# Scores and values by key group, fused dots and wide stack loads in a two-layer attention and expert kernel

### What is the reference?

```python
x = L0_attn_x                                    # (4, 256, 256)
xn = _layernorm(x)
s = attention0(xn)      # 32 query heads of 8, 8 key/value groups; softmax(q k^T / sqrt(8)) v, then @ wo
# experts, per token and for each of 8 heads (t = token):
h = silu(xn @ W_up.T + b_up) @ W_down.T + b_down            # 128 wide
# two top-8 searches over 45 keys, the 8 best of their 64 pair sums -> indices, scores sc
z = silu(einsum('btd,bthkd->bthk', h, down_embed[indices]) * softmax(sc))
out = einsum('bthk,bthkd->btd', z, up_embed[indices])       # 256 wide
x = x + s * silu(out)
xn = _layernorm(x)
s = attention1(xn)      # 16 query heads of 16, 4 key/value groups, causal with ALiBi slopes, then @ Wo + bo
g = silu(int8_quantised_linear(xn))
y = x + s * g
```

### Which lines change?

The stack loads become six transfers for each batch and layer: one per part of the queries, which is broadcast over its pairs, and one per part for the keys (eighteen or sixteen before). Layer 0's stack rows 72 to 124 are cleared once and its three rows of ones move to rows 125 to 127, so its matmuls contract over 125 and 128 rows. The scores by key are computed for two query heads of one key group in one matmul of 512 columns (layer 0), and for four heads and 128 queries (layer 1). Layer 1 works in 12 units per batch instead of 16 heads, with one slope matmul per unit. The products with the values take two units at a time, and their accumulator is held as two times 256 columns. The dots are eight multiply-and-sum instructions instead of one multiply and one reduction. Biases are added by one broadcast matmul. All four order lists are new; their text is left out here.

```diff
-MAX_AT = (STACK0, SLOPES + SLOPE_ROWS)
+MAX_AT = (P - PARTS, SLOPES + SLOPE_ROWS)
+CLEARED_FROM = 64
+UNITS = (H0, QUADS[1] * 3)
+IN_HALF = ((H0 // 2, H0 // 2), (QUADS[1], 2 * QUADS[1]))
+AT_ONCE = 2
+PRODUCTS = tuple(n // AT_ONCE for n in UNITS)
+FIRST_HALF = tuple(n // AT_ONCE for n, _ in IN_HALF)
-RING, PROBS, SCORES, TURNS, OUT_HELD = 4, 4, 3, 3, 2
+RING, PROBS, SCORES, TURNS = 4, 4, 3, 3
...
+def pair_of(n):
+    return n // 4, n % 4 // 2, n % 2
+def quad_of(n):
+    if n < QUADS[1]:
+        return n, 0, 0
+    k = n - QUADS[1]
+    return 2 * (k // 4) + k % 2, 1, k % 4 // 2
+def block_of(layer, a):
+    n, first = (sum(1 for p, _ in PAIRS[layer] if p in of) for of in ((a,), range(a)))
+    return slice(WIDTH[layer] * first, WIDTH[layer] * (first + n)), n
...
             def load_stack(layer, b):
                 hd = WIDTH[layer]
                 sp.wait_ge(stored[layer], STORED * (b + 1))
-                wait_from(sp, scores_ready[layer], HEADS[layer] * b)
-                for n, (a, c) in enumerate(PAIRS[layer]):
-                    r = slice(hd * n, hd * (n + 1))
-                    sp.dma_start(stackk[layer][r, :, :], scratchk[layer][c].rearrange("(d g) t -> d g t", d=hd))\
+                if layer == 0 and b == 0:
+                    sp.wait_ge(cleared, 1)
+                wait_from(sp, scores_ready[layer], UNITS[layer] * b)
+                for a in range(PARTS):
+                    r, n = block_of(layer, a)
+                    src = scratchq[layer][a].rearrange("(d h) c t -> d (h c t)", d=hd)
+                    dst = stackq[layer][r, :, :].rearrange("r h t -> r (h t)")
+                    sp.dma_start(dst, src.unsqueeze(1).broadcast_to([hd, n, src.shape[1]]))\
                         .then_inc(stack_in[layer], 16)
-                    sp.dma_start(stackq[layer][r, :, :], scratchq[layer][a].rearrange("(d h) c t -> d (h c) t", d=hd))\
+                    src = scratchk[layer][0:n].rearrange("c (d g) t -> d c (g t)", d=hd)
+                    sp.dma_start(stackk[layer][r, :, :].rearrange("r g t -> r (g t)"), src)\
                         .then_inc(stack_in[layer], 16)
...
+            nc.gpsimd.memset(stackk[0][CLEARED_FROM:P, :, :], 0.0)
+            nc.gpsimd.memset(stackq[0][CLEARED_FROM:P, :, :], 0.0).then_inc(cleared, 1)
+            pool.wait_ge(cleared, 1)
             nc.gpsimd.memset(full(v0), 0.0)
             nc.gpsimd.memset(full(v1), 0.0).then_inc(cleared, 1)
-            pool.wait_ge(cleared, 1)
+            pool.wait_ge(cleared, 2)
...
             def max0(b, m):
                 if m == 0:
                     pe.wait_ge(stack_in[0], STACK_IN[0] * (b + 1))
-                ps, r = bank("max0", H0 * b + m), slice(0, STACK0)
+                ps, r = bank("max0", H0 * b + m), slice(0, MAX_AT[0])
                 for t in range(TT):
                     ins = mm(ps[:, t * S:(t + 1) * S], stackq[0][r, m, t * P:(t + 1) * P], stackk[0][r, m // QUAD, :],
                              start=True, stop=True)
...
-                ps, r = bank("max1", H1 * b + m), slice(0, MAX_AT[1])
-                for t in range(TT):
-                    q, at, width = slice(t * P, (t + 1) * P), t * P, (t + 1) * P
-                    mm(ps[:, at:at + width], stackq[1][:, m, q], stackk[1][:, m % KV1, 0:width], start=True, stop=False)
-                    mm(ps[:, at:at + width], slopeq[r, m, q], slopek[r, 0:width], start=False, stop=False)
-                    ins = mm(ps[:, at + width - P:at + width], full(identb), full(maskb), start=False, stop=True)
+                u, tq, tk = quad_of(m)
+                ps, q, k = bank("max1", UNITS[1] * b + m), slice(tq * P, (tq + 1) * P), slice(tk * P, (tk + 1) * P)
+                each = ps[:, :].rearrange("p (j k) -> p j k", k=P)
+                mm(each, slopek[:, 0, q], slopeq[:, QUAD * u:QUAD * (u + 1), k], start=True, stop=False)
+                for j in range(QUAD):
+                    ins = mm(ps[:, j * P:(j + 1) * P], stackq[1][:, QUAD * u + j, q], stackk[1][:, u, k], start=False,
+                             stop=tq != tk and j == QUAD - 1)
+                if tq == tk:
+                    ins = mm(each, full(identb), maskb[:, :].unsqueeze(1).broadcast_to([P, QUAD, P]), start=False, stop=True)
                 ins.then_inc(filled["max1"], 1)
...
-                a, r = score_bank(0, H0 * b + m), slice(0, MAX_AT[0] + PARTS)
-                for kc in range(TT):
-                    ins = mm(scores[:, a, kc * S:(kc + 1) * S], stackk[0][r, m // QUAD, kc * P:(kc + 1) * P], stackq[0][r, m, :],
-                             start=True, stop=True)
-                ins.then_inc(scores_ready[0], 1)
+                u, kc, pair = pair_of(m)
+                hd = QUAD * u + 2 * pair
+                mm(scores[:, score_bank(0, UNITS[0] * b + m), :], stackk[0][:, u, kc * P:(kc + 1) * P], stackq[0][:, hd:hd + 2, :],
+                   start=True, stop=True).then_inc(scores_ready[0], 1)
 
             def sc1(b, m):
                 if m == 0:
                     pe.wait_ge(nmax_in[1], 16 * (b + 1))
-                a, r = score_bank(1, H1 * b + m), slice(0, MAX_AT[1] + PARTS)
-                for kc in range(TT):
-                    k, at, q, width = slice(kc * P, (kc + 1) * P), kc * S, slice(kc * P, S), S - kc * P
-                    mm(scores[:, a, at:at + width], stackk[1][:, m % KV1, k], stackq[1][:, m, q], start=True, stop=False)
-                    mm(scores[:, a, at:at + width], slopek[r, k], slopeq[r, m, q], start=False, stop=False)
-                    ins = mm(scores[:, a, at:at + P], full(identb), full(maskT), start=False, stop=True)
+                u, tq, tk = quad_of(m)
+                q, k, hd = slice(tq * P, (tq + 1) * P), slice(tk * P, (tk + 1) * P), slice(QUAD * u, QUAD * (u + 1))
+                to = scores[:, score_bank(1, UNITS[1] * b + m), :].rearrange("p (j q) -> p j q", q=P)
+                mm(to, slopek[:, 1, k], slopeq[:, hd, q], start=True, stop=False)
+                ins = mm(to, stackk[1][:, u, k], stackq[1][:, hd, q], start=False, stop=tq != tk)
+                if tq == tk:
+                    ins = mm(to, full(identb), maskT[:, :].unsqueeze(1).broadcast_to([P, QUAD, P]), start=False, stop=True)
                 ins.then_inc(scores_ready[1], 1)
 
-            def values_wait(layer, b, u):
-
-                if u % (QUADS[layer] // 2) == 0:
-                    half = 2 * u // QUADS[layer]
-                    earlier = handed[("pv0", "pv1")[layer], b, 0]
-                    if OUT_HELD < OUT_BLOCKS and half == 1:
-                        pe.wait_ge(ctx_in[layer], 2 * b + 1)
-                    elif earlier:
-                        pe.wait_ge(ctx_in[int(earlier[0][2])], 2 * earlier[1] + (2 if OUT_HELD < OUT_BLOCKS else half + 1))
-                pe.wait_ge(exp_done[layer], HEADS[layer] * b + QUAD * (u + 1))
-
-            def pv0(b, u):
-                if u == 0:
+            def values_wait(layer, b, n):
+
+                earlier = handed[("pv0", "pv1")[layer], b, 0]
+                if n == FIRST_HALF[layer]:
+                    pe.wait_ge(ctx_in[layer], 2 * b + 1)
+                elif n == 0 and earlier:
+                    pe.wait_ge(ctx_in[int(earlier[0][2])], 2 * earlier[1] + 2)
+                pe.wait_ge(exp_done[layer], UNITS[layer] * b + AT_ONCE * (n + 1))
+
+            def pv0(b, n):
+                if n == 0:
                     pe.wait_ge(drained["qkv0"], 2 * (b + 1))
-                values_wait(0, b, u)
-                blk, second = u // 2, u % 2
-                lead = WIN * u + (0 if second else LEAD)
-                for kc in range(TT):
-                    for j in range(QUAD):
-                        slot = nth[0, H0 * b + QUAD * u + j] % PROBS
-                        ins = mm(outs[WIN * j:WIN * (j + 1), blk % OUT_HELD, :], v0[:, kc, lead:lead + WIN], probs[:, slot, kc * S:(kc + 1) * S],
-                                 start=(not second and kc == 0), stop=(second == 1 and kc == TT - 1))
+                values_wait(0, b, n)
+                for i in range(AT_ONCE):
+                    u, kc, pair = pair_of(AT_ONCE * n + i)
+                    second = u % QUAD // 2
+                    strip, lead = 2 * (u % 2) + pair, WIN * u + (0 if second else LEAD)
+                    ins = mm(outs[WIN * strip:WIN * (strip + 1), :], v0[:, kc, lead:lead + WIN],
+                             probs[:, nth[0, UNITS[0] * b + AT_ONCE * n + i] % PROBS, :],
+                             start=(not second and kc == 0), stop=(second == 1 and kc == TT - 1))
                 ins.then_inc(pv_done[0], 1)
 
-            def pv1(b, u):
-                if u == 0:
+            def pv1(b, n):
+                if n == 0:
                     pe.wait_ge(drained["qkv1"], 2 * (b + 1))
-                values_wait(1, b, u)
-                for kc in range(TT):
-                    for j in range(QUAD):
-                        slot = nth[1, H1 * b + QUAD * u + j] % PROBS
```

(109 more changed lines are left out.)

218 lines of the change are left out of this document (92 added, 126 removed).

### Where does the old version spend its time?

The page is one execution under the profiler, slowest core; times in us unless marked ns, Lnnn a source line. Parts: engine busy times, 40 slices in busy tenths (PEclk is TensorE's granted clock), DMA queues, the critical chain, the costliest instruction groups (busy, mean ns, idle before and its releaser), DMA issues.

```text
span 812.6 us, 10275 instructions
## 1 busy us (share of the span) xinstructions
PE 523.2 (64%) x3144; PEld 349.9 (43%) x3144; DVE 631.3 (78%) x1880; ACT 252.5 (31%) x664; POOL 537.2 (66%) x520
## 2 busy tenths in 40 slices
PE   5511487587734677777556777777366787777376
PEld 4400264344522354346333554356343554555254
DVE  2585898999818999899589999889489895864431
ACT  3300141264301115434232244423321263343012
POOL 0277777777777777777777777778777777750000
PEclk9955577788865678889958798878866598896678
DMA  8168755544797557856975555966865578540500
GB/s 299 53 176 172 212 146 154 151 140 143 185 163 220 143 145 180 194 147 171 163 220 142 143 165 158 192 187 165 160 208 142 152 191 208 144 123 0 103 2 14
DMA packets 48789, 125.49 MB, mean 154 GB/s; under 512 B 11739, under 2 KB 21531, under 8 KB 47678
## 3 DMA queue, kind: packets, MB, share of 16 engines
q0 software_dynamic: 32768, 100.70, 46.7%
q1 hardware_dynamic: 15366, 23.84, 13.0%
q10 hardware_dynamic: 600, 0.30, 0.1%
HBM read 119.52 MB, written 4.98 MB: 153 GB/s over the span
## 4 chain that ended last, share of the span: by engine, by line
POOL 34%; DVE 20%; PE 15%; issue 14%; DMA 13%; ACT 2%; SPq 1%; POOLq 0%; ACTq 0%; DVEq 0%
POOL rows L510 34%; DMA rows<-experts_table,idx 11%; DVE nmax L1185 6%; PE experts L785 5%; DVE z L1155 3%; DVE hot L1153 3%; DVE acc L1177 2%; PE turn L545 2%; PE turn L640 1%; PE turn L556 1%; DMA bup<-w_bup 1%; DMA stackq<-nmaxT 1%; DVE nmax L1192 1%; PE outs L723 1%; PE scores L688 1%
## 5 line engine op out<-in xcount | busy, mean ns | idle before, releaser
L510 POOL DMA_INDIRECT rows<-experts_table,idx x512 | 536.0, 1047 | 188.1 <-issue 147.5
L785 PE MATMUL experts<-rows,diag 128*128 128x256 f32 x384 | 141.0, 522 | 90.6 <-ACT diag L999 86.8
L785 PEld LDWEIGHTS experts<-rows,diag 128*128 128x128 f32 x384 | 93.7, 259 | 122.3 <-ACT diag L999 85.0
L945 ACT ACTIVATE probs<-scores 128x512 f32<-128x512 f32 (+1 forms) x192 | 97.8, 560 | 113.9 <-PE outs L723 43.2
L1153 DVE TENSOR_TENSOR hot<-rows,h 128x1024 f32<-128x1024 f32 x64 | 77.9, 1218 | 68.5 <-DMA rows<-experts_table,idx 68.3
L1177 DVE SCALAR_TENSOR_TENSOR acc<-rows,zs,acc 128x256 f32<-128x256 f32 x304 | 125.5, 476 | 0.5
L640 PE MATMUL turn<-stackk,stackq 72*128 72x256 bf16 x256 | 57.8, 344 | 74.1 <-DVE nmax L1185 47.5
L993 ACT ACTIVATE zt<-za 128x8 f32<-128x8 f32 x64 | 13.4, 209 | 239.5 <-DVE za L1156 239.4
L1185 DVE TENSOR_REDUCE nmax<-turn 128x2 f32<-128x512 f32 x128 | 81.7, 682 | 4.0 <-PE turn L640 3.4
L1155 DVE TENSOR_REDUCE z<-hot 128x8 f32<-128x1024 f32 x64 | 78.1, 1220 | 2.2
L999 ACT ACTIVATE diag<-ident,zs 128x128 f32<-128x128 f32 x192 | 63.1, 394 | 38.4 <-DVE zs L1162 38.4
(11 more groups left out here) (150 smaller groups left out, 801.5 us busy)
## 6 DMA issues: line engine op xcount, KB each, us to landing
stackq<-scratchq SPq DMA_DIRECT2D x68, 128.0 KB
rows<-experts_table,idx POOLq DMA_INDIRECT x512
scratchq<-parts SPq DMA_DIRECT2D x8, 384.0 KB, 3.2
stackk<-scratchk SPq DMA_DIRECT2D x68, 32.0 KB
xnext<-x SPq DMA_DIRECT2D x4, 256.0 KB, 3.9
wup<-w_wup SPq DMA_DIRECT2D x1, 1024.0 KB, 5.6
slopeq<-c_slopeq SPq DMA_DIRECT2D x1, 1024.0 KB, 6.1
xres<-x SPq DMA_DIRECT2D x4, 256.0 KB, 6.6
```

The costliest lines, as they stand in the source:

```text
L510: nc.gpsimd.indirect_dma_start(rows[:, slot, c, :], None, tab, bass.IndirectOffsetOnAxis(ap=idx[:, b % 2, t, TOP * h + c:TOP * h + c + 1], ...
L785: ins = mm(experts[:, s // FH, :], diag[:, g % 2, k, :], rows[:, g % RING, k, PRIV:ROW], start=(s % FH == 0 and k == 0), stop=(s % FH == F ...
L945: fn(probs[:, at % PROBS, 0:width], scores[:, at % SCORES, 0:width], ACT.Exp).then_inc(exp_done[layer], 1)
```

### What were the times without the change?

| what | us |
|---|---|
| median of three runs | 814.32 |
| lowest, highest | 811.63, 815.11 |
| the profiled execution: its own time | 814.5 |
| its span in the trace | 812.6 |
| VectorE busy (1880 instructions) | 631.3 |
| GpSimd busy (520) | 537.2 |
| TensorE matmuls busy (3144) | 523.2 |
| ScalarE busy (664) | 252.5 |
| mean granted TensorE clock, share of full | 0.762 |

### What happened to the run time?

The edit saved 3.1% of the run time.

The changed kernel takes 785.54 us, the median of ten runs (783.37 to 790.79); the kernel before takes 810.89 us, the median of ten as well. The ratio is 0.9685, with an interval of 0.9651 to 0.9719. The profiled execution took 786.99 us, and its span is 785.2 us against 812.6 us, 27.4 us less.

What follows compares the result with a forecast made beforehand. The prediction took GpSimd's row gathers, issued one after another, to bound the kernel. Its terms summed as 814.3 - 8 (waits and long gathers) - 0.8 (dots in the tail) - 4 (loads) + 2 (products) = 803.5; forecast 804 us, range 790 to 815.

Steps and rivals of the forecast that it cites:

- nothing in the change touches the gathers themselves: Gather stretch on GpSimd: nearly all that the change frees on TensorE and VectorE there is off the path.
- perhaps some long gathers: Gather stretch: faster dots might also remove some gathers longer than the median, say 3 us.
- The waits for VectorE's sums: Gather stretch: GpSimd waited 7.3 us for VectorE's sums, and most of it, say 5 us, would go.
- The cost of one multiply-and-sum: Dots on VectorE: an estimated 0.2 us apiece, 1.6 us a group, 0.8 less; 0.8 us of the saving in the tail.
- the forecast's way to a slower kernel: Dots on VectorE: 0.4 us per multiply-and-sum, 3.2 us a group instead of 2.44, about 828 us; slower by over 0.5%: 0.10.
- The last stack loads: Tail: six wide transfers instead of sixteen carry the same bytes in 8 us instead of 12, 4 us less.
- The products with the values: Tail: two column strips at once over wider operands instead of four strips, about 2 us more.

### Why was the prediction wrong?

**What made the kernel faster.** It was the dots, by what they no longer do to the gathers. Before, one multiply over 128 x 1024 elements with both inputs in SBUF ran 1.22 us, and a gather that GpSimd began meanwhile stood still until it ended. The gathers are the chain that sets the time, one after another for 690.8 us, so each held gather lengthens the kernel. Held time behind this multiply was 31.8 us in the profiled execution, and behind the multiply-and-sums it is 3.0 us. All gathers together took 536.0 us and now take 505.9. With the old dots back in the changed kernel the ratio to the kernel before is 1.006; with only the new dots in the kernel before the time is 781.77 us, ratio 0.9605, against 0.9685 for the whole change, and the gathers take 504.6 us there. GpSimd had waited only 0.4 us beyond its pauses before, so VectorE's saved time had next to nothing to shorten but the gathers.

**Why eight multiply-and-sums don't hold the gathers.** Their shortness isn't enough. With the old multiply cut into eight pieces of 0.29 us, and one reduction behind them, the changed kernel took 811.14 us, as slow as before: the pieces overlap, and 18 gathers waited for the end of the whole run, up to 1.9 us each. With a tiny one-input instruction between the pieces the time held behind the dots fell from 22.1 to 5.1 us. A multiply-and-sum comes with such a break, since its accumulator is read by a short instruction of its own after each; it is not the spacing, for they start every 0.21 us and the bare pieces every 0.20. But the kernel with pieces and breaks, whose VectorE was 86% busy, still took 808.3 us, with 16.2 us of waiting beyond the pauses. So in the new order the saved second pass may count too. That part is not shown by itself.

**The step that failed** was "nothing in the change touches the gathers themselves", so that what is freed on VectorE lies off the path. It put 3 us on "perhaps some long gathers"; the term measures 30.1 us. The prediction had the clue in its hands, the 50 us by which 512 gathers exceeded their median, up to 2.05 us for one, and didn't ask which instruction ran beside the long ones. The predicted 804 us (range 790 to 815) was missed by 18 us. This term was 27 us too small; the waits and the first gather, below, took 14 us of that back, and the tail gave 3 more.

**The waits for VectorE's sums** were put at 7.3 us, of which 5 us would go. They weren't there to be had. The 7.3 us (24 times, put down to `acc`) are 24 pauses of 0.30 us, and GpSimd pauses 0.30 us before every gather, whatever it is put down to. Beyond that pause it stood still for only 0.4 us before. After, it is 5.1 us, nearly all of it one wait of 5.1 us at 246 us: TensorE stood 7.6 us at the first matmul of `max0`, whose stack had not landed, and the expert sum that frees the slot comes behind it in the new order. The term was -5 us and measures +5.

**The cost of one multiply-and-sum** was estimated at 0.2 us, 1.6 us a group. It measures 0.21 us from start to start and 1.8 us for the last group, so this was nearly right, and the forecast's way to a slower kernel (0.4 us each) did not come up.

**The last stack loads** were put at 8 us instead of 12. From the first issue to the first matmul it is 8.8 us (732.57 to 741.42) instead of 12.0 (756.00 to 768.03; the prediction's 756.3 us is the second issue), so 3.2 us less and not 4.

**The products with the values** at two strips were put at 2 us more. From the first scores by key of the last batch to its first context turn it is 16.9 us (757.79 to 774.66) instead of 15.3 us (784.00 to 799.29), 1.6 us more. The stretch holds the scores too; the products by themselves keep TensorE busy for 6.5 us of it instead of 3.4. The forecast was about right for the stretch.

**What the forecast left out at the two ends.** The first gather starts 3.9 us later. The new clearing on GpSimd, one instruction of 6.92 us, held up a two-element instruction of VectorE for 4.69 us instead of 0.17, in the chain that leads to the first gather. Starting the clearing only after the first normalisation freed that instruction but brought the first gather forward by only 0.7 us and changed no total (0.9679 against 0.9685), because the constants' landing, a pause of 2.7 us on TensorE and a lower clock behind it took its place. In the tail 2.0 us were gained between the last gather and the first stack load, where the forecast had 0.8, and 2.8 us behind the context turn, where it had nothing. The output projection's eight matmuls over 256 columns took 3.99 us at a granted clock of 0.72 in their stretch before and 1.89 us at 0.96 after; that the clock was higher there is seen, why it was is open.

**The parts together**: 3.9 us later at the start, 30.1 us less in the gathers, 4.8 us more waiting for slots, 6.0 us less in the tail, 27.4 us in all. Everything but the dots (orders, wide loads, shared keys, full rows) is worth less than nothing: with the old dots put back in the changed kernel it costs 0.6% (1.0031 to 1.0089). Which of those parts costs it is open; none was tried alone.

### What carries over to other kernels?

Where a chain of GpSimd gathers sets the time, a VectorE instruction that holds a gather is on the path for that time. Here these were the ones with two inputs in SBUF, and some with one, as a cast; reductions never were. Compare the mean of the gathers with their median first (1047 and 947 ns here), and look up what ends just before each long one ends. Cutting such an instruction up did nothing here while the pieces ran into each other (811.14 us), and little with small instructions between them (808.30 us), though the held time was gone by then; an instruction that does the work in one pass with its own breaks brought all of it.

### What did the runs show of the hardware?

- A gather of 0.946 us waits at one point, 0.126 us after its start, for the end of a VectorE instruction that came first, and ends 0.82 us after it. In the two traces with the multiply of 1.22 us it held all 103 gathers that started 0.05 us or more behind it and reached that point over 0.02 us before its end. Where the two start closer together either can come first, and the one that comes second pays: in the kernel before, a cast from 50.27 us on took 0.61 us instead of 0.56, beside a gather of 0.95 us that started at 50.30.
- Counted in the same way over all eight traces, the float32 to bfloat16 cast, with one input, held 21 of 21 gathers, reductions over 1024 elements held none of 88, and the two-input product that reads PSUM none of 31.
- Two-input instructions that overlap can count as one: the longest holds were 1.9 us behind eight pieces, and 2.1 us in the changed kernel with the old dots back, where three accumulating instructions ran straight into the multiply (574.14 us: a gather of 3.02 us). They don't always. Of 52 gathers held by the eight pieces, 34 waited for one piece only, and of those caught by an accumulating instruction with another overlapping it, 8 in eight traces waited for the whole run and 319 for the one.
- It goes the other way too: VectorE's TENSOR_SCALAR over 2 elements took 4.69 us and ended 0.02 us after GpSimd's clearing of 64 x 8192 bfloat16 elements (2.49 + 6.92 us). The normalisation's statistics ran under the same clearing in 0.75 and 0.25 us, as without it. By the same section of "SBUF — State Buffer" in the Trainium skill, tensor_scalar can enter modes that use both port pairs, and whichever engine issues first keeps the shared pair for its whole instruction; this trace agrees in that the clearing had started 2.25 us earlier, but it doesn't show the mode.
- A multiply-and-sum is two instructions in the trace, 0.29 us with the sum and 0.08 us for reading it, and the pair repeats every 0.21 us for 128 elements.
